# Attention scores as fp32 matmuls on whole q and k, two heads in one 128-column transpose

**Profile.** How to read it: one execution, slowest core, us unless ns; L and a number is a source line. 1 busy time by engine, 2 the same in 40 slices (tenths; PEclk the granted TensorE clock), 3 DMA queues, 4 the chain that set the end, 5 groups by cost and what they waited for, 6 DMA issues and landing times.

```text
span 1825.4 us, 39972 instructions
## 1 busy us (share of the span) xinstructions
PE 1771.7 (97%) x13868; PEld 1696.5 (93%) x13868; DVE 1007.5 (55%) x2586; ACT 843.1 (46%) x2134; POOL 549.3 (30%) x772
## 2 busy tenths in 40 slices
PE   6999999999999999988999999999999999999998
PEld 3799999999999999977999999999999999999998
DVE  4888888888888888875623332333233323332332
ACT  5777777777777777765422222222222222222211
POOL 2355555655555555540101010101010101010110
PEclk8999999999999999998999999999999999999999
DMA  9401111111111111128211201120112012101110
GB/s 273 121 28 52 52 52 52 52 52 52 52 41 40 48 52 52 53 73 235 75 41 59 65 25 46 58 65 20 51 58 65 19 52 58 60 24 52 58 52 14
DMA packets 68534, 111.52 MB, mean 61 GB/s; under 512 B 7552, under 2 KB 29196, under 8 KB 68496
## 3 DMA queue, kind: packets, MB, share of 16 engines
q1 hardware_dynamic: 68496, 111.03, 19.7%
HBM read 91.91 MB, written 19.10 MB: 61 GB/s over the span
## 4 chain that ended last, share of the span: by engine, by line
issue 47%; POOL 4%; SPq 2%; DMA 1%; POOLq 0%; ACT 0%; DVE 0%; ACTq 0%
POOL res L1439 2%; POOL res L1435 1%; POOL x_r L1427 1%; SPq L110 1%; SPq L114 1%; DMA x_in<-x_after_attention 0%; DMA bias<-gated_fc_bias_rows 0%; SPq L116 0%; DMA out_dram<-res 0%; SPq L1230 0%; POOLq L1144 0%; POOLq L1210 0%; SPq L1232 0%; SPq L1234 0%; POOLq L1433 0%
## 5 line engine op out<-in xcount | busy, mean ns | idle before, releaser
L1357 ACT ACTIVATE act_f<-f_ps,fc_b 128x256 f32<-128x256 f32 x288 | 136.8, 475 | 718.7 <-PE f_ps L1284 687.7
L1400 DVE CAST act_hi<-act_f 128x256 fp32r<-128x256 f32 x288 | 96.4, 335 | 622.3 <-ACT act_f L1357 622.3
L1090 POOL TENSOR_TENSOR rpow<-ssg,minus_half 128x8 f32<-128x8 f32 x128 | 222.6, 1739 | 312.4 <-DVE ssg L995 312.4
L1294 PE MATMUL z_ps<-w_hi_other,act_hi 128*128 128x288 f32 x1024 | 220.8, 297 | 4.2 <-DVE act_lo L1402 4.2
L1294 PE MATMUL z_ps<-w_hi_other,act_lo 128*128 128x288 f32 x1024 | 220.8, 296 | 0.0
L1294 PE MATMUL z_ps<-w_lo_other,act_hi 128*128 128x288 f32 x1024 | 219.5, 295 | 0.0
L732 ACT ACTIVATE pr<-ts_ps,neg_max 128x128 f32<-128x128 f32 x512 | 145.8, 368 | 96.3 <-DVE neg_max L950 96.3
L1439 POOL TENSOR_TENSOR res<-res,gate 128x576 f32<-128x576 f32 x32 | 45.7, 1452 | 436.5 <-DVE gate L1417 436.5
L1284 PE MATMUL f_ps<-h_hi,w_hi_other 128*128 128x256 f32 x1024 | 167.2, 286 | 1.9 <-DVE w_lo_other L135 1.9
L1294 PEld LDWEIGHTS z_ps<-w_lo_other,act_hi 128*128 128x128 f32 x1024 | 165.1, 189 | 0.0
L1294 PEld LDWEIGHTS z_ps<-w_hi_other,act_hi 128*128 128x128 f32 x1024 | 160.7, 189 | 4.7 <-DVE act_lo L1402 4.6
(11 more groups left out here) (180 smaller groups left out, 3965.8 us busy)
## 6 DMA issues: line engine op xcount, KB each, us to landing
xin<-x_dram SPq DMA_DIRECT2D x32, 288.0 KB, 2.9
xres<-x_dram SPq DMA_DIRECT2D x32, 288.0 KB, 3.2
gate<-gate_msa_rows SPq DMA_DIRECT2D x32, 288.0 KB, 4.0
x_after_attention<-x SPq DMA_DIRECT2D x32, 288.0 KB, 2.1
res<-x_after_attention SPq DMA_DIRECT2D x32, 288.0 KB, 5.1
bias<-gated_fc_bias_rows SPq DMA_DIRECT2D x32, 288.0 KB, 5.5
gate<-gate_mlp_rows SPq DMA_DIRECT2D x32, 288.0 KB, 5.8
out_dram<-res SPq DMA_DIRECT2D x32, 288.0 KB, 2.1
```

What stands on the lines that cost most here:

```text
L1090: nc.gpsimd.tensor_tensor(rpow[:, :], ssg[:, :], minus_half[:, :], ALU.pow).then_inc(qk_pow, 1)
L1294: ins = nc.tensor.matmul(z_ps[:, i, c, 0:NH], a[:, m % 2, tok], w[:, at, c * NH:(c + 1) * NH], start=(m == 0 and n == 0), stop=(m == MT - ...
L1357: nc.scalar.activation(act_f[:, :], f_ps[:, m % 2, 0:2 * T], ACT.Gelu_apprx_tanh, bias=fc1_b[:, m:m + 1]).then_inc(gelu_done, 1)
L1400: nc.vector.tensor_copy(act_hi[:, m % 2, :], act_f[:, :]).then_inc(act_hi_made, 1)
```

**Timings so far.**

- Time, median of 3 runs: 1825.66 us (1822.22 to 1832.91)
- Profiled execution, its own time: 1827.21 us
- Its span: 1825.4 us
- TensorE matmul busy: 1771.7 us, 97% of the span
- TensorE weight load busy: 1696.5 us, 93%
- VectorE busy: 1007.5 us, 55%
- ScalarE busy: 843.1 us, 46%
- GpSimd busy: 549.3 us, 30%

**Task.**

```python
mod = silu(c) @ ada_w.T + ada_b                    # six vectors of 576 for each element
h = modulate(rmsnorm(x, g1, D), scale_msa, shift_msa)
q, k, v = split_heads(h @ qkv_w.T + qkv_b)         # 16 heads of 36
q = rmsnorm(q, qg, 36) * 36 ** -0.5
k = rmsnorm(k, kg, 36)
attn = softmax(einsum('bhqd,bhkd->bhqk', q, k))
o = einsum('bhqk,bhkd->bhqd', attn, v)
x = x + gate_msa * (merge_heads(o) @ proj_w.T + proj_b)
h2 = modulate(rmsnorm(x, g2, D), scale_mlp, shift_mlp)
x = x + gate_mlp * (gelu(h2 @ fc1_w.T + fc1_b) @ fc2_w.T + fc2_b)
```

**Modification.** q and k are no longer split and stacked. The normalized q and k go into one tile of eight 64-column places (36 columns used, the rest zero). Four fp32 transposes of 128 columns, each with two heads, bring them into the upper halves of two PSUM banks, one ScalarE copy takes them out, and each head's scores are one fp32 matmul over 36 rows: heads on rows 0 to 35 write one bank, heads on rows 64 to 99 the other. The softmax reads the scores there. The stack, its three operations, the rounded identity and one of the two copies are gone.

```diff
-        qk = sb("qk", [P, 2, HG, HD], F32)
-        stack = sb("stack", [P, 2 * HG * ST], F32R)
+        qk = sb("qk", [P, 2 * HG, HALF], F32)
         v = sb("v", [P, G, HG, VW], BF16)
         v_rest = sb("v_rest", [P, HG, HD], F32)
-        qs = sb("qs", [P, HG * T], F32R)
-        ks = sb("ks", [P, HG * T], F32R)
+        qkt = sb("qkt", [P, HG * T], F32)
...
-        ts_ps = ps("ts_ps", [P, BANK])
-        tk_ps = ps("tk_ps", [P, BANK])
+        st_ps = ps("st_ps", [P, 2, BANK])
+        s_half = st_ps[:, :, 0:2 * T]
+        t_half = st_ps[:, :, 2 * T:4 * T]
...
+        heads = [(e, j, 2 * j + e) for e in range(2) for j in range(2)]
+
+        def s_block(e, j):
+            return st_ps[:, e, j * T:(j + 1) * T]
+
+        def t_block(n):
+            return st_ps[:, n // 2, (2 + n % 2) * T:(3 + n % 2) * T]
+
+        def by_bank(t):
+            return t.rearrange("p (a b) -> p a b", a=2)
...
-            def stacks_transposed(u, before):
-
-                for w, dst in ((1, tk_ps), (0, ts_ps)):
-                    if w == 0 and before:
-                        pe.wait_ge(exp_done, HG * (u - 1))
-                    for i in range(HG):
-                        c = w * half + i * ST
-                        ins = nc.tensor.transpose(dst[0:ST, i * T:(i + 1) * T].bitcast(F32R),
-                                                  stack[:, c:c + ST], ident_r[:, :])
-                ins.then_inc(stack_t, 1)
+            def qk_transposed(u, before):
+
+                if before:
+                    pe.wait_ge(exp_done, HG * (u - 1))
+                for n in range(HG):
+                    ins = nc.tensor.transpose(t_block(n), qk[:, 2 * n:2 * n + 2, :].rearrange("p a b -> p (a b)"), ident[:, :])
+                ins.then_inc(qk_t, 1)
 
             def scores(u):
 
-                pe.wait_ge(stack_read, 2 * (u - 1))
-                for i in range(HG):
-                    ins = nc.tensor.matmul(ts_ps[:, i * T:(i + 1) * T], qs[0:ST, i * T:(i + 1) * T],
-                                           ks[0:ST, i * T:(i + 1) * T], start=True, stop=True)
+                pe.wait_ge(qkt_made, u - 1)
+                for j in range(2):
+                    for e in range(2):
+                        rows = slice(e * HALF, e * HALF + HD)
+                        ins = nc.tensor.matmul(s_block(e, j), qkt[rows, j * T:(j + 1) * T],
+                                               qkt[rows, (2 + j) * T:(3 + j) * T], start=True, stop=True)
                 ins.then_inc(scores_done, 1)
 
...
                 if one:
-                    pe.wait_ge(qk_lo, u)
-                    pe.wait_ge(qk_dup, u)
-                    stacks_transposed(u, early > 0 or g >= 2)
+                    pe.wait_ge(qk_scaled, u)
+                    qk_transposed(u, early > 0 or g >= 2)
...
-                for i in range(HG):
-                    nc.scalar.activation(pr[:, i * T:(i + 1) * T], ts_ps[:, i * T:(i + 1) * T], ACT.Exp,
-                                         bias=neg_max[:, i:i + 1]).then_inc(exp_done, 1)
+                for n, (e, j, _) in enumerate(heads):
+                    nc.scalar.activation(pr[:, n * T:(n + 1) * T], s_block(e, j), ACT.Exp,
+                                         bias=neg_max[:, n:n + 1]).then_inc(exp_done, 1)
...
-                if one:
-                    act.wait_ge(qk_hi, u)
-                    nc.scalar.activation(stacked(2), stacked(0), ACT.Copy).then_inc(qk_dup, 1)
...
-                    act.wait_ge(stack_t, u)
+                    act.wait_ge(qk_t, u)
                     if early > 0 or g >= 2:
                         act.wait_ge(scores_done, u - 1)
-                    nc.scalar.activation(qs[0:ST, :], ts_ps[0:ST, :], ACT.Copy).then_inc(stack_read, 1)
-                    nc.scalar.activation(ks[0:ST, :], tk_ps[0:ST, :], ACT.Copy).then_inc(stack_read, 1)
+                    nc.scalar.activation(by_bank(qkt[:, :]), t_half, ACT.Copy).then_inc(qkt_made, 1)
...
-                    nc.vector.tensor_reduce(neg_max[:, :], ts_ps[:, :].rearrange("p (a b) -> p a b", b=T), AX_X, ALU.max,
-                                            negate=True).then_inc(max_done, 1)
+                    nc.vector.tensor_reduce(by_bank(neg_max[:, :]), s_half.rearrange("p a (b c) -> p a b c", c=T), AX_X,
+                                            ALU.max, negate=True).then_inc(max_done, 1)
...
-                    nc.vector.tensor_tensor(qk[:, :, :, :].rearrange("p a b c -> p (a b) c"),
+                    if early > 0 or g >= 2:
+                        dve.wait_ge(qk_t, u - 1)
+                    nc.vector.tensor_tensor(qk[:, :, 0:HD],
                                             q_ps[:, (g + 1) % 2, 0:QK].rearrange("p (a c) -> p a c", c=HD),
                                             rqk[:, :].unsqueeze(2).to_broadcast([P, 2 * HG, HD]),
                                             ALU.mult).then_inc(qk_scaled, 1)
-                    dve.wait_ge(qk_scaled, u)
-                    if early > 0 or g >= 2:
-                        dve.wait_ge(stack_t, u - 1)
-                    nc.vector.tensor_copy(stacked(0), qk[:, :, :, :]).then_inc(qk_hi, 1)
-                    dve.wait_ge(qk_hi, u)
-                    nc.vector.tensor_tensor(stacked(1), qk[:, :, :, :], stacked(0).bitcast(F32), ALU.subtract
-                                            ).then_inc(qk_lo, 1)
                 if three:
 
```

More of the change, by code:

```diff
@@ L48 @@
 QD = D // 4
-ST = 3 * HD
+HALF = P // 2
 VW = 3 * HD + 2
@@ L172, in attention_stage @@
         qk_gain = sb("qk_gain", [P, 2, HG], F32)
-        ident_r = sb("ident_r", [P, P], F32R)
         xin = sb("xin", [P, D], F32)
@@ L233, in attention_stage @@
         coef_ps = [t[:, 0:KT * B] for t in (pt_ps, pt_ps, y_flat, y_flat)]
-        half = HG * ST
+        heads = [(e, j, 2 * j + e) for e in range(2) for j in range(2)]
[5 more added lines that the diff above has]
+            return t.rearrange("p (a b) -> p a b", a=2)
         def v_part(g, part):
             return v[:, g, :, 1 + part * HD:1 + (part + 1) * HD]
[L244 to L248, removed]
         cond_in = sem("cond_in")
@@ L270, in attention_stage @@
         ident_made = sem("ident_made")
-        ident_r_made = sem("ident_r_made")
         gains_made = sem("gains_made")
@@ L300, in attention_stage @@
         qk_scaled = sem("qk_scaled")
[L301 to L305, removed]
+        qk_t = sem("qk_t")
+        qkt_made = sem("qkt_made")
         scores_done = sem("scores_done")
@@ L498, in _ @@
             x_transposed(0)
-            pe.wait_ge(ident_r_made, 1)
             pe.wait_ge(constants, 1)
@@ L542, in probs_transposed @@
                     pe.wait_ge(probs_split, u - 2)
-                for i in range(HG):
-                    pe.wait_ge(exp_done, (u - 2) * HG + i + 1)
-                    ins = nc.tensor.transpose(pt_ps[:, i * T:(i + 1) * T], pr[:, i * T:(i + 1) * T], ident[:, :])
+                for n in range(HG):
+                    pe.wait_ge(exp_done, (u - 2) * HG + n + 1)
+                    ins = nc.tensor.transpose(pt_ps[:, n * T:(n + 1) * T], pr[:, n * T:(n + 1) * T], ident[:, :])
                 ins.then_inc(probs_t, 1)
             def values(g):
-                for i in range(HG):
+                for n, (_, _, i) in enumerate(heads):
                     out_ = o_ps[:, i * VW:(i + 1) * VW]
-                    nc.tensor.matmul(out_[:, 0:1 + 3 * HD], pt_hi[:, i * T:(i + 1) * T], v[:, g, i, 0:1 + 3 * HD],
+                    nc.tensor.matmul(out_[:, 0:1 + 3 * HD], pt_hi[:, n * T:(n + 1) * T], v[:, g, i, 0:1 + 3 * HD],
                                      start=True, stop=False)
-                    ins = nc.tensor.matmul(out_[:, 0:1 + 2 * HD], pt_lo[:, i * T:(i + 1) * T], v[:, g, i, 0:1 + 2 * HD],
+                    ins = nc.tensor.matmul(out_[:, 0:1 + 2 * HD], pt_lo[:, n * T:(n + 1) * T], v[:, g, i, 0:1 + 2 * HD],
                                            start=False, stop=True)
@@ L823, in _ @@
             nc.vector.memset(zero[:, :], 0.0)
+            nc.vector.memset(qk[:, :, :], 0.0)
             nc.vector.memset(v[:, :, :, 0:1], 1.0).then_inc(constants, 1)
@@ L832, in _ @@
                                     ALU.mult).then_inc(silu_made, 1)
-            dve.wait_ge(ident_made, 1)
-            nc.vector.tensor_copy(ident_r[:, :], ident[:, :]).then_inc(ident_r_made, 1)
             dve.wait_ge(gains_in, 64)
```

**Outcome.** Change in run time: +1.2%.

The changed kernel takes 1846.41 us (median of 4 runs, 1845.68 to 1848.63), against 1825.63 us for the kernel before beside it: a ratio of 1.0116, 95% interval 1.0093 to 1.0139. It is 20.8 us slower.

A forecast was written before the change was run, and what follows sets the result against it. TensorE was taken to bound the attention stage; per unit, 0.53 us more for scores less 0.27 from transposes gave net 0.26 us, or 33 us over 128 units, hence 1859 us, range 1804 to 1876 us.

The forecast's parts named there:

- TensorE bounds the stage and relief elsewhere is worth nothing: Attention stage: matmuls busy 99.90 of 100 us, so three splitting operations and a copy less on VectorE and ScalarE count nothing.
- fewer transposes give back 0.27 us: q and k transposes on TensorE: eight taking 0.63 us become four fp32 ones taking 0.36, 0.27 us less a unit.
- eight plain fp32 records of 128 columns need 0.92 us: Score matmuls: four rounded ones taking 0.39 us become eight plain fp32 records at 0.115 us, 0.53 us more a unit.
- no new wait comes: Copy before the scores: one instead of two, still covered by six or seven matmuls, so no new wait.
- a restart of the array between the two layouts: TensorE, between the two layouts: a restart would work against the gain from heads running side by side; no size given.
- The strongest way to the other side: Scores: paired heads side by side, eight records in 0.46 us, 0.20 gained a unit, near 1800 us; faster by over 0.5%: 0.28.

**Why the prediction was right, and where its size was off.**

The kernel became 20.8 us slower because each score matmul, taken in plain fp32, is two records on TensorE (two instructions in the trace) instead of one, and TensorE is what the attention stage waits for. With the scores rounded to fp32r, one record each, their low parts left out and all else as changed, the kernel took 1810.0 us: 36.4 us less than the changed kernel and 17.4 less than the kernel before beside it. That prices the second records.

Times below are per unit of four heads, 128 units in all.

- That TensorE bounds the stage and relief elsewhere is worth nothing: right, or nearly. VectorE's busy time fell by 102 us and ScalarE's by 105 us, and the time rose; TensorE's steps outside the q, k, v matmuls, the scores and their transposes fell by 0.027 us, which is all that the relief can have given there.
- That fewer transposes give back 0.27 us: right in kind, 0.228 on average over the units (0.623 to 0.395 us).
- That eight plain fp32 records of 128 columns need 0.92 us, 0.53 more than before: this term was mis-sized. The price of one record, estimated at 0.115 us, was near: over all 128 rows they end 0.11 us apart, and eight take 0.81 us. But heads on rows 0 to 35 and heads on rows 64 to 99 run side by side, two records at a time, so the changed kernel's eight take 0.645 us, 0.248 more than before. With all heads on the same rows they took 1.086 us, and the kernel 1900.3 us.
- That no new wait comes: wrong. Scores over 36 rows, between q, k, v matmuls over 128, have a price of their own. The weight load engine sat idle for 0.29 us before the scores of each unit (0.04 before), and the q, k, v matmuls around them took 0.156 us more. With plain fp32 over all 128 rows the idle time was gone (0.02 us) and all but 0.036 us of the 0.156 with it (2.924 us against 2.888), and with rounded fp32 on the halves both stayed (0.29 and 3.042 us), so this is the layout and, but for the 0.036 us, not the number format. The copy that the scores wait for is not the cause, as it had ended 0.62 us or more before them. The prediction had named a restart of the array between the two layouts, but gave it no price. The Trainium skill, in "TensorEngine Tiling (Array Packing)", section "Key Properties", says that different tiles can run weight loads and matmuls in parallel and that "Mode switching requires drain". This case's traces agree with the first by the pairs 0.11 us apart; the 0.29 us of idle time fit the second, though no record names a drain.
- The strongest way to the other side, side by side for a gain of 0.20 us and 1800 us: the overlap was there, 0.44 us, but the layout that allows it costs 0.40 us in the q, k, v and score steps, so the two nearly cancel. With the scores over all 128 rows, without the halves, the kernel took 1857.7 us, 11.3 more than with them.

The sum was then +0.248 + 0.156 - 0.228 - 0.027 = +0.149 us a unit where 0.26 was forecast. Over 128 units the difference of 0.111 us is 14 us; the gap between 1859 and 1846.4 us is 12.6 us. That it is so small is in part luck: the forecast left the overlap of 0.44 us out of its sum and put the layout's 0.40 us at nothing, and these two errors have opposite signs.

**What to carry to other kernels.**

Where TensorE is the limit, count its records before giving up a split: here three operations and a copy taken off VectorE and ScalarE gained 0.027 us a unit of four heads at the most that shows, while a second record on each of four matmuls a unit cost 0.275 us. Heads on separate row halves do run two at a time, but going into that layout and back cost 0.40 us each time, so here it paid only with enough records between the two changes. Eight just paid for it (0.44 us saved). Four did not: with rounded scores on the halves the q, k, v matmuls and the scores took 3.412 us a unit, and with the four rounded scores over 108 rows of the kernel before 3.285 us. A gain and a cost that come from the same decision have to be priced together; the trace of the kernel before showed neither.

**What was unexpected in the hardware.**

The order of the score matmuls made no difference: with both matmuls of one row half issued ahead of the other's, the records still ended in pairs, 402.48 and 402.49 to 402.82 and 402.83 us, and the scores took 0.652 us a unit against 0.645. Records on one half follow each other 0.11 us apart and took 1.086 us for eight when all lay on the same rows. So 0.652 us leaves room for eight only if records of the second half began before those of the first half, issued ahead of them, were through; the trace does not say which record belongs to which head. The two halves also wrote different PSUM banks in every run that had them, so whether the overlap needs that is not shown.

The cost of the 36-row layout lies mostly within the scores' own step, 0.277 us of the 0.397, and not in the matmuls around it. It was measured with all heads on rows 0 to 35, where no two records ran side by side, so it is not a price of using both halves.
